# Packing the dispatched rows of a two-layer mixture of experts and splitting its shared expert around the block loop

**Trace summary.** One profiled execution on the slowest core, in us unless ns is written; L12 is line 12 of the kernel. 1 busy time (PEld: TensorE's weight loads), 2 busy tenths in 40 slices (PEclk: granted clock), 3 DMA queues, 4 the chain that ended last, 5 costly groups with the idle time before them and its releaser, 6 DMA issues.

```text
span 348.3 us, 6358 instructions
## 1 busy us (share of the span) xinstructions
PE 260.2 (75%) x1815; PEld 187.6 (54%) x1815; DVE 245.2 (70%) x800; ACT 168.0 (48%) x433; POOL 156.8 (45%) x248
## 2 busy tenths in 40 slices
PE   1827637999991788988999999988469089999900
PEld 0627525999980355544333333557257059999700
DVE  8787593788876971757899998458576018888725
ACT  3477431556553156457666677773523015655400
POOL 7207880476665003302767754310037704777620
PEclk9976865999996599998999999999859559999955
DMA  7996829155512507992533300000002261456037
GB/s 255 400 361 222 307 95 298 44 151 148 166 35 71 172 25 196 239 269 83 125 94 91 93 2 3 2 2 0 0 32 107 93 194 44 153 153 205 18 114 247
DMA packets 30472, 46.23 MB, mean 133 GB/s; under 512 B 5391, under 2 KB 23573, under 8 KB 30056
## 3 DMA queue, kind: packets, MB, share of 16 engines
q1 hardware_dynamic: 24776, 33.97, 31.5%
q0 software_dynamic: 5664, 11.87, 11.0%
HBM read 27.98 MB, written 20.61 MB: 140 GB/s over the span
## 4 chain that ended last, share of the span: by engine, by line
PE 44%; DVE 19%; DMA 11%; POOL 10%; issue 9%; ACT 4%; SPq 1%; POOLq 0%; DVEq 0%; ACTq 0%
PE bank L314 16%; PE bank L1074 6%; POOL slots_x L566 5%; PE bank L1037 5%; PE bank L1050 4%; POOL results L577 3%; PE bank L321 3%; PE bank L969 3%; DVE bank L1458 3%; DVE wl L1230 3%; DMA results<-ysb,xp 3%; DMA yg<-results 2%; DMA w_raw<-in_experts 2%; PE bank L878 2%; DVE xn L1245 2%
## 5 line engine op out<-in xcount | busy, mean ns | idle before, releaser
L577 POOL DMA_INDIRECT results<-ysb,xp x62 | 60.9, 983 | 51.5 <-issue 35.6
L1458 DVE CUSTOM_DVE_ANT_0 bank<-bank,dec 128x512 f32<-128x512 f32 (+3 forms) x128 | 60.1, 518 | 12.8 <-PE bank L1037 11.9
L842 ACT ACTIVATE ct<-bank 128x512 f32<-128x512 f32 (+1 forms) x96 | 44.7, 518 | 17.4 <-PE bank L1050 16.5
L566 POOL DMA_INDIRECT slots_x<-xn,slot x32 | 33.8, 1056 | 33.2 <-DVE slot L1307 24.2
L314 PE MATMUL bank<-wh,xT_h 128*128 x124 | 41.6, 336 | 1.5 <-DVE xT_l L1357 1.5
L722 ACT ACTIVATE xT_h<-bank 128x256 fp32r<-128x256 f32 x62 | 23.8, 385 | 38.7 <-PE bank L969 36.8
L623 POOL TENSOR_SCALAR_AFFINE_SELECT ct<-ct 128x256 f32<-128x256 f32 x64 | 24.7, 407 | 39.5 <-ACT ct L842 39.3
L676 ACT ACTIVATE sg<-bank 128x128 f32<-128x128 f32 x78 | 21.6, 277 | 38.0 <-PE bank L314 38.0
L1330 DVE TENSOR_TENSOR hm<-sg,bank 128x128 f32<-128x128 f32 x78 | 22.4, 287 | 24.8 <-ACT sg L676 24.7
L1357 DVE TENSOR_TENSOR xT_l<-bank,xT_h 128x256 fp32r<-128x256 f32 x62 | 26.3, 424 | 18.7 <-ACT xT_h L722 18.7
L1037 PE MATMUL bank<-stk_q,stk_k 96*128 96x512 bf16 (+3 forms) x128 | 34.3, 310 | 2.4 <-DMA stk_q<-parts_d 0.9
(11 more groups left out here) (188 smaller groups left out, 665.9 us busy)
## 6 DMA issues: line engine op xcount, KB each, us to landing
xp<-slots_x SPq DMA_DIRECT2D x30, 257.0 KB, 2.9
w_raw<-in_experts SPq DMA_DIRECT2D x17, 384.0 KB, 7.5
yg<-results SPq DMA_DIRECT2D x16, 256.0 KB, 4.8
slots_x<-zeros SPq DMA_DIRECT2D x2, 1285.0 KB, 11.4
parts_d<-part SPq DMA_DIRECT2D x6, 384.0 KB, 5.0
stk_k<-parts_d SPq DMA_DIRECT2D x8, 192.0 KB, 3.8
stk_q<-parts_d POOLq DMA_DIRECT2D x8, 192.0 KB, 4.4
slots_x<-zeros SPq DMA_DIRECT2D x1, 1413.5 KB, 7.2
```

The source lines that it names most:

```text
L566: pool.indirect_dma_start(slots_x, where, xn[:, t, :], None)\
L577: pool.indirect_dma_start(results, where, ysb[c % RING][:], None, bounds_check=4 * N - 1, oob_is_err=False).then_inc(s_ys[c % RING], 16)
L842: act.activation(ct[n % 6][:, a:b], bank[2 + i][:, 0:b - a], ACT.Exp).then_inc(s_exp, 1)
L1458: dve.tensor_tensor_reduce(s_i, s_i, dec[:, SEQ - w:SEQ], 1.0, NEG, ALU.add, ALU.max, mmax[g % 2][:, n % G * QT + i:n % G * QT + i + 1])\
```

**Old kernel.**

| what | value |
|---|---|
| median of 3 runs (lowest to highest) | 348.5 us (345.52 to 349.64) |
| span of the profiled execution | 348.3 us |
| mean granted TensorE clock, as a share of full speed | 0.869 |
| TensorE, VectorE, ScalarE, GpSimd busy | 75%, 70%, 48%, 45% |
| chain that ended last: TensorE, VectorE, DMA, GpSimd, issue | 44%, 19%, 11%, 10%, 9% |
| zero fill of the slots, 3 DMAs | 1,285 KB twice and 1,413.5 KB |
| 17 expert weights, each | 384 KB, 7.5 us from issue to landing (median) |

**Task.**

```
x = x + 0.5 * ffn(layernorm(x))
x = x + attention(layernorm(x))
x = x + 0.5 * ffn(layernorm(x))

def ffn(x):                       # 16 experts of width 128, 2 per row, and a shared one
    logits = x @ Wr.T + bias
    probs = softmax(logits)
    topk_val, topk_idx = top_k(probs, 2)
    w = topk_val / (sum(topk_val) + 1e-9)
    y_e = (silu(x @ Wg[e]) * (x @ Wu[e])) @ Wd[e]      # for the two experts e of a row
    routed = sum over the two of w * y_e
    shared = (silu(x @ sWg) * (x @ sWu)) @ sWd
    return routed + shared
```

**Patch.** Rows of an expert now follow those of the one before without gaps, so that the buffer holds 2,048 rows. A block is a window of 128 rows that begins at a row read from a register; the number of blocks stays 31. Rows of a window that aren't its block's are kept from being written: VectorE makes a table `inv` that adds 2^29 to their row numbers, and ScalarE adds it for each block (`where`). VectorE makes the tables in two pieces (`block_sums`, `block_table`) within the shared expert, with one more matmul between. The zero fill is gone. All expert weights are requested at the start, where some waited for scatters before. In the first layer four tiles of the shared expert come ahead of the block loop and four behind it; in the second all eight stay ahead. The ring of loaded blocks goes from 12 to 8, each loaded by a DMA of its own. The new bounds of the shared loops of ScalarE and VectorE are as those of TensorE, and are left out.

```diff
-    XRING = 12
-    NQ, QRING = (NB + 1) // 2, XRING // 2
+    XRING = 8
+    WIN = 2 * N - P
...
-    slots_x = nc.dram_tensor("slots_x", (NB * P, XW), F32, kind="Internal").ap()
+    slots_x = nc.dram_tensor("slots_x", (2 * N, XW), F32, kind="Internal").ap()
...
-        r6 = ExitStack()
-        sb("below_zeros", [P, 2 * KT * N], F32, r6)
-        zeros = sb("zeros", [P, 11, XW], F32, r6)
-        r6.close()
...
-        EARLY = 8
+        AHEAD = (4, NT)
...
-            load_expert(0)
-            rows_of = slots_x.rearrange("(p a) d -> p a d", p=P)
-            sp.wait_ge(s_zero, 2)
-            for a, n in ((0, 11), (11, 10), (21, 10)):
-                sp.dma_start(rows_of[:, a:a + n, :], zeros[:, 0:n, :]).then_inc(s_fill, 16)
+            for q in range(E + 1):
+                load_expert(q)
...
-            for q in range(1, EARLY + 3):
-                load_expert(q)
...
-            for q, (gate_sem, count) in zip(range(EARLY + 3, E + 1, 2), ((s_to, 2), (s_sc[0], 8 * NT), (s_to, 3))):
-                sp.wait_ge(gate_sem, count)
-                load_expert(q)
-                load_expert(q + 1)
             def blocks(f):
-                def load(q):
-                    n = min(2, NB - 2 * q)
-                    rows = slots_x[2 * q * P:(2 * q + n) * P, :].rearrange("(a p) d -> p a d", p=P)
-                    sp.dma_start(xp[q % QRING][:, 0:n, :], rows).then_inc(s_xb[q % QRING], 16)
-
+                at = {}
+
+                def windows(lo):
+                    regs = [sp.alloc_register(f"window{f}_{i}") for i in range(lo, min(lo + XRING, NB))]
+                    sp.load(regs, wini[0:1, lo:lo + len(regs)])
+                    for i, reg in enumerate(regs):
+                        at[lo + i] = sp.snap(reg, donate=True, min_val=0, max_val=WIN)
+
+                def load(b):
+                    sp.dma_start(xb[b % XRING], slots_x[bass.ds(at[b], P), :]).then_inc(s_xb[b % XRING], 16)
+
+                sp.wait_ge(s_win, f + 1)
+                windows(0)
                 for i in range(4):
                     sp.wait_ge(s_sc[i], 16 * NT // 2 * (f + 1))
-                for q in range(QRING):
-                    load(q)
+                for b in range(XRING):
+                    load(b)
                 if f == 0:
                     for j, w in enumerate((q_w, k_w, v_w)):
                         sp.dma_start(wa_raw[j][:], w).then_inc(s_was[j], 16)
                     sp.dma_start(dec[:], masks[:, 0:SEQ]).then_inc(s_dcy, 16)
+                for b in range(XRING, NB):
+                    if b % XRING == 0:
+                        windows(b)
+                    sp.wait_ge(s_ix, f * NB + b - XRING + 1)
+                    load(b)
...
-                        if f == 0 and k == 0 and half == 0:
-                            pool.wait_ge(s_fill, 48)
...
-                        pool.wait_ge(*landed(f, c))
+                        pool.wait_ge(s_ix, f * NB + c + 1)
                         pool.wait_ge(s_ye, f * NB + c + 1)
-                        where = bass.IndirectOffsetOnAxis(ap=xb[c % XRING][:, D:XW].bitcast(U32), axis=0)
-                        pool.indirect_dma_start(results, where, ysb[c % RING][:], None, bounds_check=4 * N - 1,
+                        to = bass.IndirectOffsetOnAxis(ap=where[:, c:c + 1], axis=0)
...
-                    for q in (1, 2):
+                    for q in (7, 8):
                         split_high(q)
                 act.wait_ge(s_sec, f + 1)
                 act.activation(top[:, 0, :], top[:, 1, :], ACT.Exp).then_inc(s_pk, 1)
                 load_table(ACT.Silu)
+                act.wait_ge(s_slot, 2 * f + 1)
+                act.activation(cn[:], bank[4][:, 0:E], ACT.Copy).then_inc(s_cn, 1)
                 if f == 0:
-                    for q in range(3, EARLY):
+                    for q in (9, 10, 11, 12):
                         split_high(q)
...
+                shared(0, AHEAD[f], f * NJ)
+                j0 = f * NJ + AHEAD[f]
...
+                        if b == 0:
+                            act.wait_ge(s_inv, f + 1)
+                        act.activation(where[:, b:b + 1], xb[b % XRING][:, D:XW], ACT.Identity,
+                                       bias=inv[:, b:b + 1]).then_inc(s_ix, 1)
...
                 over_blocks(step)
+                if AHEAD[f] < NT:
+                    shared(AHEAD[f], NT, j0 + NB)
...
-            split_high(0)
+                if 2 <= r <= 4:
+                    split_high(r - 2)
+            split_high(3)
             logits_out(0, 0)
+            split_high(4)
             logits_out(0, 1)
+            for q in (5, 6):
+                split_high(q)
...
+                def shared(lo, hi, j0):
+                    for i in range(lo, hi + 2):
+                        j = j0 + i - lo
+                        if i < hi:
+                            gate_up(j, j % 2, j < 2, rows(i), w_s)
+                        if i == 1:
+                            pe.wait_ge(s_cn, f + 1)
+                        if lo <= i - 1 < hi:
+                            hidden_turn(j - 1, (j - 1) % 2, j - 1 < 2)
+                        if lo <= i - 2 < hi:
+                            if i - 2 - lo >= 2:
+                                pe.wait_ge(s_ysh, f * NT + i - 3)
+                            elif lo:
+                                pe.wait_ge(s_ye, f * NB + NB + i - 3 - lo)
+                            down(j - 2, j % 2, lambda b: (wh, wl)[b][:, E, KT * GU:WE])
+                        if i == 3:
+                            pe.wait_ge(s_sums, f + 1)
+                            pe.matmul(bank[0][:, 0:3 * NB], ones_f[:].to_broadcast([P, P]),
+                                      diag[:].rearrange("p i b -> p (i b)"), start=True, stop=True).then_inc(s_tab, 1)
+
+                j0 = f * NJ
+                shared(0, AHEAD[f], j0)
+                j0 += AHEAD[f]
+                pe.wait_ge(s_ysh, f * NT + AHEAD[f])
                 if f == 0:
                     pe.wait_ge(s_wlo_v, E + 1)
 
...
                 pe.wait_ge(s_bex, f + 1)
+                pe.wait_ge(s_inv, f + 1)
                 pe.wait_ge(s_sc[3], 8 * NT * (f + 1))
                 keep_busy(bank[5], 6)
...
+                if AHEAD[f] < NT:
+                    shared(AHEAD[f], NT, j0 + NB)
...
-                cnt = big[:, 0:E * NT].rearrange("p (e k) -> p e k", k=NT)
-                link(tt(cnt, bank[4][:, 0:E].unsqueeze(2).to_broadcast([P, E, NT]),
-                        kk[:, None, :].to_broadcast([P, E, NT]), ALU.is_gt))
-                link(red(nblk[:], cnt, AX.X, ALU.add))
                 before = big[:, 0:E * E].rearrange("p (e g) -> p e g", g=E)
-                link(tt(before, nblk[:, None, :].to_broadcast([P, E, E]), lt[:], ALU.mult))
+                link(tt(before, bank[4][:, None, 0:E].to_broadcast([P, E, E]), lt[:], ALU.mult))
                 link(red(base[:], before, AX.X, ALU.add))
...
-                ends = big[0:1, 0:NB * (E - 1)].rearrange("p (b e) -> p b e", e=E - 1)
-                link(tt(ends, base[0:1, None, 1:E].to_broadcast([1, NB, E - 1]),
-                        bno[:].unsqueeze(2).to_broadcast([1, NB, E - 1]), ALU.is_le))
-                with nc.allow_low_precision(reason="sums of whole numbers, exact in float32"):
-                    link(red(bex[:], ends, AX.X, ALU.add))
-                dve.tensor_scalar(bexi[:, 0:NB], bex[:], float(WE), None, ALU.mult).then_inc(s_bex, 1)
...
+            def block_sums(f):
+                tt, red = dve.tensor_tensor, dve.tensor_reduce
+                dve.wait_ge(s_cn, f + 1)
+                cnt = big[:, 0:E * NT].rearrange("p (e k) -> p e k", k=NT)
+                link(tt(cnt, cn[:].unsqueeze(2).to_broadcast([P, E, NT]), kk[:, None, :].to_broadcast([P, E, NT]),
+                        ALU.is_gt))
+                link(red(nblk[:], cnt, AX.X, ALU.add))
+                before = big[:, 0:E * E].rearrange("p (e g) -> p e g", g=E)
+                link(tt(before, nblk[:, None, :].to_broadcast([P, E, E]), lt[:], ALU.mult))
+                link(red(base[:], before, AX.X, ALU.add))
+                dve.scalar_tensor_tensor(out=tab[:, 1, :], in0=nblk[:, 0:E - 1], scalar=-1.0 * P, in1=cn[:, 0:E - 1],
+                                         op0=ALU.mult, op1=ALU.add)
+                link(dve.tensor_scalar(tab[:, 0, :], base[:, 1:E], part_no[:, 0:1], None, ALU.is_le))
+                link(tt(tab[:, 1, :], tab[:, 0, :], tab[:, 1, :], ALU.mult))
+                link(tt(tab[:, 2, :], tab[:, 0, :], cn[:, 1:E], ALU.mult))
+                link(red(sums[:], tab[:], AX.X, ALU.add))
+                tt(diag[:], sums[:].unsqueeze(2).to_broadcast([P, 3, NB]),
+                   ident[:, None, 0:NB].to_broadcast([P, 3, NB]), ALU.mult).then_inc(s_sums, 1)
+
+            def block_table(f):
+                tt = dve.tensor_tensor
+                dve.wait_ge(s_tab, f + 1)
+                dve.tensor_scalar(bexi[:, 0:NB], bank[0][0:1, 0:NB], float(WE), None, ALU.mult).then_inc(s_bex, 1)
```

(138 more changed lines are left out.)

**Estimate beforehand.** The prediction took the first loop's opening to be bound by two nearly equal chains, VectorE's splits and the row scatters, and the second layer by scatters; 4 - 3 + 0.6 + 0.5, about 2 us, gave 346.0 us, range 342.0 to 349.5.

**After the run.** The kernel now needs 0.95% more time.

The changed kernel takes 349.81 us (median of 20 runs, 348.25 to 352.2), the kernel before 346.77 us (20 runs, 343.74 to 349.64): a ratio of 1.0095, with a 95% interval of 1.007 to 1.012. So it is slower by about 1%. The profiled executions alone would mislead: the one shown before the prediction has a span of 348.3 us and that of the changed kernel 347.6 us (its own time was 349.44 us, 1.8 us above its span). What counts is therefore read stretch by stretch, from two profiles of each kernel.

A forecast was written before the change was run, and what follows sets the result against it.

The forecast's parts named there:

- The loop opens about 4 us earlier: First layer, before the block loop: VectorE ends at 48 to 49 us, scatters land at 49 to 50; gain about 4 us.
- about 3 us are given back behind the loop: Behind the first layer's loop: four shared tiles come first, so combine starts about 11 us behind the last block; minus 3.
- The second layer gains 0.6 us: Second layer, bound by the scatters: order kept, two block-counting operations of 0.3 us leave the path; gain 0.6 us.
- 0.5 us at the start: Kernel start: without zero fill first statistics may start 0.5 us earlier, which weight splits moved before routing may use up.
- The way to the other side: First layer: VectorE, delayed by tables and splits, opens the loop no earlier, tail stays; about 351.5 us; slower by over 1%: 0.13.

**Why the prediction was wrong.**

The main cause of the slowdown is the half of the first layer's shared expert that now stands behind the block loop. VectorE works in program order: these four tiles, the low parts of the attention weights and the bias rows all come ahead of combine. The first gathered results landed at 108.36 us, and combine began at 112.96. From the last block's copy to combine it takes 11.5 us in both profiles of the changed kernel and 7.1 and 7.2 in both of the kernel before. With that half left out, which is also less work, the kernel took 346.0 us against 349.8 beside it. With the half kept and the bias rows alone moved ahead of the loop, combine began 2.8 us earlier behind the last copy, and the kernel was 0.1% slower than the kernel before the change, where the changed kernel is 0.8 to 1% slower.

The prediction forecast 346.0 us, some 2 us less than the 348.5 us of the three runs known then; over 20 runs the kernel before took 346.77 us. Point by point:

- *The loop opens about 4 us earlier, since both VectorE and the scatters end earlier.* This is the step that failed. VectorE's end was forecast at 48 to 49 us and came at 49.0. The scatters' landing was forecast at 49 to 50 us, because they would start earlier and meet no weight loads, and came at 51.8 and 51.2 us (two profiles), hardly earlier than before: the loads of blocks, which wait for it, were issued at 52.1 and 51.5 us against 52.0 and 51.8. The first turn of a block moved from 56.4 and 54.9 us (two profiles) to 54.5 and 53.9, a mean gain of 1.5 us and not 4. The weight loads and the zero fill hadn't set the scatters' pace. GpSimd issues them beside VectorE's weight splits, which the change keeps and moves closer together: 15 of them begin between the first scatter and the last, against 12 and 13 before, and from the first issue to the last it takes 23.9 and 24.0 us against 23.0 and 22.7. So the earlier start was used up. As to single scatters, one takes 0.96 us alone and up to 1.77 beside a split, and 16 take 19.6 us of GpSimd's time. With 15 splits taken from VectorE they took 15.7 us, as in the second layer (15.6), the loop opened at 50.4 us, and the time fell from 349.8 to 347.1 us.

  The Trainium skill (SBUF — State Buffer, section on the two separate sides) says that a VectorE operation with two SBUF inputs and a GpSimd operation that reads SBUF exclude each other for a whole instruction, by a lock on a shared pair of ports. The trace agrees on the scatters: a split reads two SBUF tensors and takes 0.95 us, a scatter that begins while one runs takes 0.4 to 0.8 us longer, and two that began just before one (at 34.02 and 40.30 us, the splits at 34.05 and 40.47) took 0.96 us. It does not show a split held up by a scatter in turn: those two pairs of splits took 1.83 and 1.82 us, as others did. No run tells such a lock from another effect between the two engines.
- *Of that, about 3 us are given back behind the loop.* The mechanism was right and the term too small, first by a slip: the prediction put combine at 11 us behind the last block instead of 7, which is 4 us and not the 3 in its sum. Measured, it is 11.5 us instead of 7.1, 4.4 us later. Some 0.6 us of it come back, because combine then no longer waits for single results: to the first pair of normalised rows it is 15.9 us from the last copy in both profiles, against 11.8 and 12.5 before, so 3.7 us net.
- *The second layer gains 0.6 us.* Right: routing to first scatter takes 7.1 us and not 7.7. A little more is gained up to the first turn of a block, which comes 31.9 us behind the start of routing and not 32.8 and 32.9, so 0.9 us in all.
- *0.5 us at the start, which earlier splits may use up.* The first statistics began at 3.6 and 3.7 us instead of 3.8; the first scatter at 25.4 and 24.4 us against 25.9 and 25.8. What there is of it is contained in the opening.

Together: 1.5 and 0.9 us gained, 3.7 lost, 1.3 us slower by the rows. The medians give 2.0 us (349.82 against 347.81 us on one chip) and 3.0 us (349.81 against 346.77), the ratios 2.7 and 3.3 us. The remaining 0.7 to 2.0 us isn't placed. The loops' pace, 1.40 us from one result scatter to the next against 1.39 before (medians), would be 0.6 us over 62 blocks, at the edge of what the rows resolve. That the packing itself costs some 1 us is neither shown nor excluded.

The way to the other side that the prediction named, a loop that opens no earlier with the tail behind it (351.5 us), is near to what came. But it put the blame on VectorE's tables and splits as work of its own, and not on what the splits do to GpSimd. It also took the room in front of the loop from one profile, in which VectorE ended 1.8 us behind the scatters' landing; in a second one it was 0.5 us.

With all eight tiles ahead and the packing kept, the kernel took 349.25 us, still 0.5% slower than the kernel before the change. By its rows the shorter tail gives 2.6 us there against the changed kernel, and the later opening (55.6 us) takes back 1.4; the ratios show 1.0 to 1.6 us of gain. So the half behind the loop can't be undone for free either: both places are on the path. Against the kernel before, its rows make it 0.2 us slower, and the ratio 1.7 us (0.4 to 3.1): here too more than 1 us isn't placed.

**What to carry to other kernels.**

Two chains that end within 2 us of each other must both be shortened; for the second one, ask what sets its pace while the first runs, here a neighbour engine, by comparing the same instruction where that neighbour is idle. Work that moves behind a loop stands in the program order of every engine it uses: look for what already fills that engine's wait there, and what comes next on it. And where executions differ by more than the effect, compare stretches between the same two events in several profiles, not spans.

**What the runs showed of the hardware.**

TensorE's granted clock is at its lower level (0.50, 1.2 GHz) when the warm-up matmuls in front of a block loop begin (in the changed kernel's first layer after 10.3 us without a matmul), and it rises to 1.00 (2.4 GHz) either some 3 to 4 us later or some 8 to 9 us later. Two executions of the same, changed kernel, stretches of the first loop (length; busy us of TensorE, weight loads, VectorE, ScalarE and GpSimd, each with its count of instructions; then granted clock, DMA share and GB/s); warm-up began at 51.95 us in the first:

```profile
52.00:55.00 3.00, 3.00 (x9) 1.33 (x10) 0.00 (x0) 0.00 (x0) 0.00 (x0) 0.50 0.57 144
55.00:57.00 2.00, 1.41 (x10) 1.01 (x9) 0.85 (x2) 1.02 (x4) 0.00 (x0) 0.89 0.88 257
57.00:60.00 3.00, 3.00 (x26) 2.79 (x25) 1.94 (x7) 2.13 (x9) 0.00 (x0) 1.00 0.95 289
```

and at 51.38 us in the second:

```profile
55.00:57.00 2.00, 1.35 (x7) 1.35 (x8) 0.60 (x2) 0.69 (x3) 0.00 (x0) 0.50 0.86 214
57.00:60.00 3.00, 3.00 (x16) 3.00 (x16) 1.26 (x5) 1.35 (x6) 0.00 (x0) 0.53 0.90 241
60.00:63.00 3.00, 3.00 (x28) 3.00 (x27) 2.41 (x9) 2.21 (x9) 0.30 (x1) 1.00 0.97 326
```

The first loop, from its first turn to the last copy, took 47.0 us with the early rise (one profile of eight) and 48.6 to 49.1 with the late one, whatever the kernel; the second loop 46.9 to 47.2 us with the early rise (five profiles) and 48.4 to 48.8 with the late one (three). So the moment of the rise goes with 1.2 to 2.1 us in each loop, nearly as much as the change itself. What decides between early and late was not tried.
